# One store of the output row from SyncE instead of two, and the hi parts of five weight chunks made in two pieces

## The edit

SP issues one store of the whole row of 512 outputs, after it has waited for quarter 3 and for the three earlier quarters, and then waits for this store alone. ACT issues no store. For chunks 3 to 7 ACT makes the hi part in two instructions of 256 columns, where it was one of 512. The lo parts are made as before, and PE's products have the same order; the counts of pieces that PE and DVE wait for are now kept apart for hi and lo, and both engines still wait for a whole chunk there.

```diff
--- before.py
+++ after.py
@@ -43,14 +43,15 @@
 
 BLOCKWISE = [slice(m * P, (m + 1) * P) for m in range(M1)]
 HALVED = 3
-
-
-def pieces_before(k):
+HI_HALVED = 8
+
+
+def lo_before(k):
     return 0 if k == 0 else M1 + 2 * min(k - 1, HALVED - 1) + max(k - HALVED, 0)
 
 
-def pieces_through(k):
-    return pieces_before(k + 1)
+def hi_before(k):
+    return 0 if k == 0 else M1 + 2 * min(k - 1, HI_HALVED - 1) + max(k - HI_HALVED, 0)
 
 
 WARM_UP = 5
@@ -203,9 +204,10 @@
             sp.dma_start(dense_w[:, :, :], dense_t).then_inc(dense_in, 16)
 
             sp.wait_ge(y_late_ready, 1)
-            sp.dma_start(y[:, quarters[3]], y_row[:, quarters[3]]).then_inc(y_stored, 16)
-
-            sp.wait_ge(y_stored, 16 * 2)
+            sp.wait_ge(y_early_ready, 3)
+            sp.dma_start(y, y_row[:, :]).then_inc(y_stored, 16)
+
+            sp.wait_ge(y_stored, 16)
 
         def gpsimd_program(pool):
 
@@ -247,10 +249,10 @@
                 pe.wait_ge(onehot_ready, k + 2)
                 for h, blocks in enumerate((range(0, M2), range(M2, M1))):
 
-                    pe.wait_ge(w1_hi_ready, pieces_before(k) + h + 1)
+                    pe.wait_ge(w1_hi_ready, hi_before(k) + h + 1)
                     for m in blocks:
                         fc1_product(m, k, w1_hi, False, False)
-                    pe.wait_ge(w1_lo_ready, pieces_before(k) + h + 1)
+                    pe.wait_ge(w1_lo_ready, lo_before(k) + h + 1)
                     for m in blocks:
                         last = fc1_product(m, k, w1_lo, False, False)
                 last.then_inc(onehot_used, 1)
@@ -258,11 +260,11 @@
             def fc1_chunk(k):
 
                 pe.wait_ge(onehot_ready, k + 2)
-                pe.wait_ge(w1_hi_ready, pieces_through(k))
+                pe.wait_ge(w1_hi_ready, hi_before(k + 1))
                 for m in range(M1):
                     fc1_product(m, k, w1_hi, False, False)
 
-                pe.wait_ge(w1_lo_ready, pieces_through(k))
+                pe.wait_ge(w1_lo_ready, lo_before(k + 1))
                 for m in range(M1):
                     last = fc1_product(m, k, w1_lo, False, False)
                 last.then_inc(onehot_used, 1)
@@ -270,8 +272,8 @@
             def fc1_last_chunks():
 
                 pe.wait_ge(onehot_ready, CHUNKS + 1)
-                pe.wait_ge(w1_hi_ready, pieces_through(CHUNKS - 1))
-                pe.wait_ge(w1_lo_ready, pieces_through(CHUNKS - 1))
+                pe.wait_ge(w1_hi_ready, hi_before(CHUNKS))
+                pe.wait_ge(w1_lo_ready, lo_before(CHUNKS))
                 for m in range(M1):
                     for k in range(TAIL_START, CHUNKS):
                         fc1_product(m, k, w1_hi, False, False)
@@ -366,12 +368,12 @@
             nc.scalar.activation(table_probe[:, :], nc.const_aps.tensor(0.0, [1, 1], F32), ACT.Sqrt)
 
 
-            for k in range(HALVED):
+            for k in range(HI_HALVED):
                 act.wait_ge(w1_in[LOAD_OF_CHUNK[k]], 16)
                 for cols in BLOCKWISE if k == 0 else HALVES:
                     nc.scalar.activation(w1_hi[:, k, cols], w1_raw[:, k, cols],
                                          ACT.Copy).then_inc(w1_hi_ready, 1)
-            for k in range(HALVED, CHUNKS):
+            for k in range(HI_HALVED, CHUNKS):
                 act.wait_ge(w1_in[LOAD_OF_CHUNK[k]], 16)
                 nc.scalar.activation(w1_hi[:, k, :], w1_raw[:, k, :],
                                      ACT.Copy).then_inc(w1_hi_ready, 1)
@@ -411,10 +413,6 @@
             for q in (1, 2):
                 nc.scalar.activation(y_row[:, quarters[q]], y_out[q], ACT.Identity,
                                      bias=bout_sb[:, 0:1]).then_inc(y_early_ready, 1)
-
-            act.wait_ge(y_early_ready, 3)
-            early = slice(0, half + quarter)
-            act.dma_start(y[:, early], y_row[:, early]).then_inc(y_stored, 16)
 
         def vector_program(dve):
             def make_first_onehot():
@@ -494,10 +492,10 @@
                 if k > 0:
                     make_onehot(k)
                 for h, cols in enumerate(BLOCKWISE if k == 0 else HALVES):
-                    split_lo(k, cols, w1_in[LOAD_OF_CHUNK[k]], pieces_before(k) + h + 1)
+                    split_lo(k, cols, w1_in[LOAD_OF_CHUNK[k]], hi_before(k) + h + 1)
             for k in range(HALVED, CHUNKS):
                 make_onehot(k)
-                split_lo(k, slice(0, HD1), w1_in[LOAD_OF_CHUNK[k]], pieces_through(k))
+                split_lo(k, slice(0, HD1), w1_in[LOAD_OF_CHUNK[k]], hi_before(k + 1))
             fold_batch_norm()
             dve.wait_ge(wout_in, 16)
             nc.vector.tensor_scalar(minus_wout[:, :], wout[:, :], -1.0, None,
```

## The program it belongs to

```python
oh = jax.nn.one_hot(z, C, dtype=jnp.float32).reshape(B, N * C)   # 4096 x 2304
x = oh @ w1.T + b1                                               # 512 features
x = jax.nn.relu(_bn(x, g1, be1, m1, v1))
x = x @ w2.T + b2                                                # 256 features
x = jax.nn.relu(_bn(x, g2, be2, m2, v2))
for i in range(NRD):                                             # 2 residual blocks
    r = x
    h = jax.nn.relu(_bn(x @ rw1[i].T + rb1[i], rg1[i], rbe1[i], rm1[i], rv1[i]))
    h = _bn(h @ rw2[i].T + rb2[i], rg2[i], rbe2[i], rm2[i], rv2[i])
    x = jax.nn.relu(h + r)
return (x @ wout.T + bout).reshape(-1)                           # one number per row
```

## Where the time went without the edit

| what | before |
|---|---|
| time, median of 3 runs | 63.86 us (63.7 to 63.86) |
| the profiled execution: its own time | 63.78 us |
| the profiled execution: span of its slowest core (core 1) | 62.5 us |
| spans of the 8 cores | 61.7 to 62.5 us |
| PE busy, share of the span | 59.7 us, 96% |
| DVE busy | 29.2 us, 47% |
| ACT busy | 27.0 us, 43% |
| PE's share of the chain of work that ended last | 91% |
| granted TensorE clock, every core | 1.000 |

### Profiler output for the unedited kernel

One profiled execution on the slowest core, in us unless ns is written; L12 is line 12 of the kernel. 1 busy time (PEld: TensorE's weight loads), 2 busy tenths in 40 slices (PEclk: granted clock), 3 DMA queues, 4 the chain that ended last, 5 costly groups with the idle time before them and its releaser, 6 DMA issues.

```text
span 62.5 us, 786 instructions; the slowest of 8 cores (61.7 to 62.5 us)
## 1 busy us (share of the span) xinstructions
PE 59.7 (96%) x280; PEld 48.5 (78%) x280; DVE 29.2 (47%) x72; ACT 27.0 (43%) x52; POOL 1.2 (2%) x8
## 2 busy tenths in 40 slices
PE   5999999999999999999999999999999999999980
PEld 1157888888888888888888888888888888888950
DVE  3469899936999699977000000000000054401871
ACT  5427355207564599010000445415066624853851
POOL 6100000000000000000000000000000000000000
DMA  0599999999999997210000000000000000000000
GB/s 0 105 226 227 257 302 220 295 354 289 289 282 348 363 387 298 110 55 18 0 0 0 0 0 0 0 0 0 0 0 10 0 0 0 0 0 0 0 0 1
DMA packets 3353, 6.93 MB, mean 111 GB/s; under 512 B 644, under 2 KB 646, under 8 KB 3222
## 3 DMA queue, kind: packets, MB, share of 16 engines
q1 hardware_dynamic: 3348, 6.89, 37.4%
q10 hardware_dynamic: 2, 0.00, 0.0%
HBM read 6.89 MB, written 0.00 MB: 110 GB/s over the span
## 4 chain that ended last, share of the span: by engine, by line
PE 91%; DMA 3%; ACT 1%; issue 1%; DVE 0%; ACTq 0%
PE fc_ps L225 54%; PE fc_ps L286 14%; PE even_ps L286 11%; PE odd_ps L286 6%; DMA z_rows<-z_t 3%; PE fc_ps L230 2%; PE odd_ps L298 1%; PE fc_ps L298 1%; ACT y_row L412 1%; PE fc_ps L305 1%; PE even_ps L316 1%; PE odd_ps L313 1%; DVE z_exact L490 0%; ACTq L410 0%
## 5 line engine op out<-in xcount | busy, mean ns | idle before, releaser
L225 PE MATMUL fc_ps<-onehot,w_hi 128*128 128x512 f32 x72 | 22.0, 401 | 0.0
L225 PE MATMUL fc_ps<-onehot,w_lo 128*128 128x512 f32 x72 | 21.8, 398 | 0.0
L225 PEld LDWEIGHTS fc_ps<-onehot,w_hi 128*128 128x128 f32 x72 | 13.9, 194 | 3.1
L225 PEld LDWEIGHTS fc_ps<-onehot,w_lo 128*128 128x128 f32 x72 | 13.8, 192 | 3.1
L444 DVE TENSOR_TENSOR w_lo<-w_raw,w_hi 128x512 fp32r<-128x512 f32 (+2 forms) x23 | 12.7, 569 | 2.6 <-ACT w_hi L376 2.2
L512 DVE SCALAR_TENSOR_TENSOR presum<-even_ps,bn_scale,x 128x256 f32<-128x256 f32 x4 | 1.8, 484 | 24.6 <-PE even_ps L286 24.6
L376 ACT ACTIVATE w_hi<-w_raw 128x512 fp32r<-128x512 f32 x15 | 9.5, 633 | 7.4 <-DMA w_raw<-w_t 7.1
L362 ACT ACTIVATE h<-fc_ps,bn_shift,bn_scale 128x512 f32<-128x512 f32 x4 | 3.1, 779 | 9.2 <-PE fc_ps L225 9.2
L436 DVE TENSOR_SCALAR onehot<-z_wide,cats 128x512 fp32r<-128x512 int32 x12 | 5.7, 479 | 0.1
L405 ACT ACTIVATE x<-presum,bn_shift 128x256 f32<-128x256 f32 (+1 forms) x8 | 3.5, 480 | 3.2 <-DVE presum L512 3.2
L372 ACT ACTIVATE w_hi<-w_raw 128x128 fp32r<-128x128 f32 (+1 forms) x8 | 2.4, 353 | 3.5 <-DMA w_raw<-w_t 3.5
(11 more groups left out here) (58 smaller groups left out, 34.4 us busy)
## 6 DMA issues: line engine op xcount, KB each, us to landing
w_raw<-w_t SPq DMA_DIRECT2D x18, 256.0 KB, 9.3
dense_w<-dense_t SPq DMA_DIRECT2D x1, 1536.0 KB, 12.1
z_wide<-z_t SPq DMA_DIRECT2D x2, 256.0 KB, 9.0
vectors<-bn_vectors SPq DMA_DIRECT2D x1, 35.0 KB, 9.8
z_rows<-z_t SPq DMA_DIRECT2D x1, 32.0 KB, 2.1
wout<-wout_t SPq DMA_DIRECT2D x1, 1.0 KB, 9.3
bout_sb<-bout SPq DMA_DIRECT2D x1, 0.0 KB
y<-y_row SPq DMA_DIRECT2D x1, 0.5 KB
```

What stands on the lines that cost most here:

```text
L225: return nc.tensor.matmul(fc1_ps[m][:, :], w[:, k, cols], onehot[:, k % SLOTS, :], start=first, stop=last)
```

## Measured

New time over old: 1.0040, so close to no change.

The changed kernel takes 64.07 us (median of 22 runs; 63.74 us before, also 22 runs). The ratio is 1.0040, with a 95% interval of 1.0021 to 1.0059: the change costs 0.13 to 0.38 us. Executions over 1.5% above the fastest of their kernel (four of these 22) stand in the medians, but not in the ratios and the means over executions. In the profiled execution one core, core 6, got its first indices about 1 us later than the others and ended at 63.7 us. A single late core is seen in executions of the kernel before too (in one, a core ended at 64.4 us), so core 1 is read here, as in the rows of before.

What follows compares the result with a forecast made beforehand. The prediction took PE, busy 96% of the span, as the bound up to the last products, then bias additions, stores and landing. Split nothing, store 0.18 us taken slightly smaller: 63.86 - 0.16 = 63.70 us, range 63.45 to 63.92 us.

Steps and rivals of the forecast that it cites:

- nothing in the first layer waits for ScalarE: First layer: PE's only waits, 0.8 and 0.2 us, lie before the first chunk; chunk 3's hi part has 2.37 us of slack.
- the split should therefore move the time by nothing: Hi parts in two pieces: 0.73 us against 0.63 us whole, 0.10 us more per chunk within 2.37 us of slack; effect nothing.
- dropping ScalarE's store: At the end: if landing follows the issue's end, the single store is issued by about 61.42 instead of 61.60 us, 0.18 us earlier.
- the two waits on SyncE: At the end, before SyncE's single store: waiting for quarter 3 and the three earlier quarters may give back 0.03 us.
- The case that it named beside this, in which nothing is gained at the end: Landing follows the issue's start, or the whole row takes SyncE as long as three quarters took ScalarE: no gain; less likely.
- one store of the whole row takes 0.46 us to issue and lands later: At the end: lands later than two parallel stores, one more semaphore; adds 0.1 to 0.2 us, 64.02 us; slower had chance 0.11.

## Afterwards

### Why the prediction was wrong

The prediction was 63.70 us, a gain of 0.16 us, with a range up to 63.92; the time came out at 64.07, a loss of 0.33 us by the medians.

The main cause of the loss: the split puts five more instructions into ScalarE's stream, and this brings a place where ScalarE halts for 0.31 us right behind its wait for the last sums, ahead of its two bias additions. Those started 0.37 us after that wait (0.06 before), the single store needs their result, and each core ended 0.28 us later after the wait (2.43 against 2.15 us). The same 0.37 us, and an end 2.42 us after the wait, came with the single store and five one-element instructions in place of the splits. With one split chunk more or two fewer the additions were back at 0.06 us and the core's end at 2.11 and 2.12 us. That the halt at this place hangs on the count of ScalarE's instructions is thus shown.

That it belongs to a load of instructions is read from the trace and was not tried by itself. Whenever there is a halt, a packet of instructions goes on average 1.04 to 1.10 us after the wait, and one instruction more on ScalarE moved the packet away together with the halt. ScalarE does not wait for the packet, which goes some 0.7 us after the additions have started; with two fewer split chunks it goes 1.12 us after the wait and the additions are not late. What fits both is that ScalarE halts where it asks for the load.

Step by step:

- The prediction held that nothing in the first layer waits for ScalarE, and that the split should therefore move the time by nothing. The first half was right: PE took chunk 3 more than 1 us after its hi part was ready, after the change too, and with one more split chunk the mean core span (over all cores and executions) was 61.95 us, against 61.96 before. The second half is the step that failed. It priced the new instructions by their duration and the slack around them. It did not ask what their number moves further down the same engine: a halt of 0.31 us, put at nothing.
- It held that, if the landing follows the end of the issue, dropping ScalarE's store, whose issue took 0.46 us against 0.27, gains 0.18 us. This term was mis-sized. In the kernel before, the packet of ScalarE's store went 0.36 us after the end of its issue and that of SyncE's 0.53 us after the end of its own (core 1), so the two went within 0.03 us of each other: the longer issue was made up by a shorter way to the packet. That the start of the issue is what counts would be the wrong rule to take from this. With the split alone ScalarE's issue took 1.44 us, and its packet still went 0.34 us after the end. From SyncE's issue to the end of the core it took 1.32 us with two stores and 1.21 with one, a gain of 0.11 us, of which 0.04 lie ahead of the last packet and 0.07 behind it.
- It held that the two waits on SyncE may cost 0.03 us of this. They cost 0.07: the issue starts 0.09 us after the last addition's end, 0.02 before. With the single store alone, net, the cores ended 0.04 us earlier after the wait, a quarter of the forecast 0.16. The case that it named beside this, in which nothing is gained at the end, was nearer.
- Against itself it named that one store of the whole row takes 0.46 us to issue and lands later. The issue took 0.27 us, and the core's end came no later behind it. The time forecast for this case, 64.02 us, was near the measured one, by a mechanism that was not there: that was luck.

Beside this the single store alone made the kernel slower, 64.19 against 63.79 us, though its cores were not; the time outside the longest core span grew from 1.31 to 1.49 us. With the change (1.31) and with two fewer split chunks (1.29), which have the same single store, this did not happen. What sets them apart in the traces is the load of instructions, which comes 1.27 us after the end of the span with the single store alone and inside the span with the other two. The cause stays open.

The Trainium skill, "Runtime: NRT & Kernel Launch", section "Instruction fetch mechanics", says that an engine's instructions stream in by blocks over a queue that its sequencer drives itself, and that "The cost of crossing a 16 KiB boundary is one DMA tail-bump, mostly hidden". The trace agrees that there is a load at a place set by the count of instructions. On the cost the measurement decides: 0.31 us, in the open in the change, with the split alone and with the five idle instructions, and not to be seen with one more split chunk or two fewer.

### What to carry to other kernels

An instruction added in an engine's slack is not free merely because nobody waits for it: it moves everything behind it in that engine's stream, the places where instructions are loaded too. When an engine starts late although its releaser has fired, compare it with another engine that waits for the same semaphore, look for a load of instructions about 1 us behind the wait, and add or drop one or two instructions: here one more made the delay go. Judge effects of 0.3 us in an 8-core kernel by the mean span of the cores and by a stretch that all cores share, as the slowest core of each execution scatters by as much.

### What the runs showed of the hardware

- ScalarE's halt took 0.31 us, and the packet of instructions that goes with it went about 0.7 us after the halt had ended. In the one kernel where ScalarE issued a DMA near that packet (the split alone), the issue took 1.44 to 1.71 us instead of 0.46 to 0.50.
- The packet of ScalarE's store went 0.26 to 0.36 us after the end of its issue in the kernel before, and 0.24 to 0.34 us after it where the issue was drawn out to 1.44 to 1.71 us. SyncE's went 0.46 to 0.54 us after the end of an issue of 0.27 us, in every kernel.
- With one more instruction the load moved ahead by 14.4 us (from 1.10 us after the wait to 13.3 us before it), not by one instruction; 16 activations of ScalarE start between it and that wait. This fits a sequencer that works ahead of its engine and is stopped by a wait that stands as an instruction of its own, as the one for the last sums does in the trace. Ahead of that wait the halt would be paid while the engine has work queued, behind it in the open. This was argued, not tried.
- A load of instructions 1.27 us after the end of the span went with 0.18 us more outside the span. In the kernel before it came 0.52 us after the end, and cost nothing that can be seen.
- A tile of 20 bytes, allocated ahead of the indices, the one-hot blocks and the activations, went with products of the first layer that took 2% longer on all 8 cores. Allocated last it did nothing. Yet a moved address is not needed for it: the same 0.57 us show on one core of eight in the kernel before, and on two of eight both with the split alone and with two fewer split chunks. The cause stays open.
